# Two fp32r parts with two heads in two row groups, and exponentials over four and two PSUM banks in turn, in a two-layer attention kernel

## The diff under test

In both projections ACT writes the high part of q and k in fp32r straight from PSUM, squares from PSUM, and DVE makes the low part in one instruction from PSUM; the unrounded copy and the third part are gone. The parts are stored in device memory in four bytes an element, two parts instead of three bf16 ones. In `attend` a head takes 48 contraction rows plus one. Two heads of a unit lie in partitions 0 to 48 and 64 to 112 of one stack, and each has its own matmul on its own rows, into its own bank. Units are grouped two and one in turn where their widths agree: a wide group has banks 0 to 3 and one exponential over up to 2048 elements, a narrow group banks 4 and 5 and one over up to 1024. Scores are issued two groups ahead. The buffers of probabilities are nine instead of eight. The diff, with `row_max`, constants and semaphore counts of the projections left out:

```diff
@@ -49,8 +49,9 @@
 SUB = QT // P
 C = D // P
 HM = P // DK
-PARTS = 3
-ROWS = 6 * DK
+PARTS = 2
+ROWS = 3 * DK
+PAIR = P // 2
 VW = DK + 1
 SCALE = DK ** -0.5
 EPS = 1e-5
@@ -61,8 +62,8 @@
 ROOT_MAX = 2.0 ** 100
 MASK = -1e30
 MARGIN = 1 + 1 / 64
-NSC = 3
-NPR = 8
+BANKS = (0, 4)
+RING = 3
 N_BLOCKS = B * NT
 
 
@@ -71,12 +72,25 @@
     return (r + 1) * per + c
 
 
-def before(u, n, ring):
-
-    if u >= ring:
-        return u - ring + 1
-    last = max(v for v in range(n) if v % ring == u % ring)
-    return last + 1 - n
+def prior(i, n, ring):
+
+    return i - ring if i >= ring else max(v for v in range(n) if v % ring == i % ring) - n
+
+
+def wide_narrow(quads, off):
+
+
+    units = [(n, half) for n in range(len(quads)) for half in range(2)]
+    groups, u = [], 0
+    while u < len(units):
+        same = u + 1 < len(units) and off(*quads[units[u][0]]) == off(*quads[units[u + 1][0]])
+        take = 2 if len(groups) % 2 == 0 and same else 1
+        groups.append(units[u:u + take])
+        u += take
+    if len(groups) % 2:
+        i = max(i for i, group in enumerate(groups) if len(group) == 2)
+        groups[i:i + 1] = [[unit] for unit in groups[i]]
+    return groups
 
 
 def rounds(k, engine, n):
@@ -122,9 +136,9 @@
         self.unused, self.carried = self.sb("unused", [1, 192], F32), 0
         self.flag = self.sb("flag", [1, 2], I32)
 
-        self.qs = nc.dram_tensor("q_parts", [B, H, PARTS * DK, S], BF16).ap()
@@ -225,22 +239,19 @@
         sem = lambda name: k.sem(f"{name}_{layer}")
         self.sums = sb("sums", [P, 32], BF16)
         self.bias = sb("bias", [P, 4], F32)
-        self.qf = sb("qf", [P, 4, QT], F32)
-        self.part = sb("part", [P, 4, PARTS, QT], BF16)
-        self.rest = sb("rest", [P, 2, QT], F32)
@@ -299,19 +311,14 @@
     def act_tiles(self, act, r, t):
         nc, ps = self.k.nc, self.k.ps
         for n in range(4):
-            qf = self.qf[:, n, :]
             act.wait_ge(self.qk_ready, at(r, 4 * NT, 4 * t + n + 1))
 
-            act.wait_ge(self.split, at(r, 12 * NT, 12 * (t - 1) + 3 * n + 1))
+            act.wait_ge(self.stored_part[n], at(r, 32 * NT, 32 * t))
             bias = self.bias[:, n:n + 1] if self.layer == 2 else 0.0
-            nc.scalar.activation(qf, ps[:, n, :], ACT.Identity, bias=bias).then_inc(self.qk_copied, 1)
-            act.wait_ge(self.qk_copied, at(r, 4 * NT, 4 * t + n + 1))
-
-            act.wait_ge(self.stored_part[n], at(r, 48 * NT, 48 * t))
-            nc.scalar.activation(self.part[:, n, 0, :], qf, ACT.Copy).then_inc(self.part_ready, 1)
+            nc.scalar.activation(self.part[:, n, 0, :], ps[:, n, :], ACT.Identity, bias=bias).then_inc(self.part_ready, 1)
             if n == 0:
                 act.wait_ge(self.norm_ready, at(r, NT, t))
-            nc.scalar.activation(self.sq[:, n, :], qf, ACT.Square).then_inc(self.sq_ready, 1)
+            nc.scalar.activation(self.sq[:, n, :], ps[:, n, :], ACT.Square, bias=bias).then_inc(self.sq_ready, 1)
 
     def act_v(self, act, r, t):
         nc, ps = self.k.nc, self.k.ps
@@ -334,18 +341,17 @@
 
     def dve_split(self, dve, r, t):
 
-        nc = self.k.nc
+        nc, ps = self.k.nc, self.k.ps
         for n in range(4):
-            rest = self.rest[:, n % 2, :]
-            step = lambda c: at(r, 12 * NT, 12 * t + 3 * n + c)
+            high = self.part[:, n, 0, :].bitcast(F32)
             dve.wait_ge(self.part_ready, at(r, 4 * NT, 4 * t + n + 1))
 
-            dve.wait_ge(self.split, step(-3))
-            nc.vector.tensor_tensor(rest, self.qf[:, n, :], self.part[:, n, 0, :], ALU.subtract).then_inc(self.split, 1)
-            dve.wait_ge(self.split, step(1))
-            nc.vector.tensor_copy(self.part[:, n, 1, :], rest).then_inc(self.split, 1)
-            dve.wait_ge(self.split, step(2))
-            nc.vector.tensor_tensor(self.part[:, n, 2, :], rest, self.part[:, n, 1, :], ALU.subtract).then_inc(self.split, 1)
+            dve.wait_ge(self.sq_ready, at(r, 4 * NT, 4 * t + n + 1))
+            if self.layer == 2:
+                nc.vector.scalar_tensor_tensor(self.part[:, n, 1, :], ps[:, n, :], self.bias[:, n:n + 1], high, ALU.add,
+                                               ALU.subtract).then_inc(self.split, 1)
+            else:
+                nc.vector.tensor_tensor(self.part[:, n, 1, :], ps[:, n, :], high, ALU.subtract).then_inc(self.split, 1)
 
     def dve_norms(self, dve, r, t):
@@ -390,10 +396,10 @@
             dst = (k.qs, k.ks)[n // 2]
 
             alone(sp, k)
-            sp.wait_ge(self.split, at(r, 12 * NT, 12 * t + 3 * n + 3))
+            sp.wait_ge(self.split, at(r, 4 * NT, 4 * t + n + 1))
             for part in range(PARTS):
                 to = dst[bass.ds(r, 1), HM * (n % 2):HM * (n % 2) + HM, part * DK:(part + 1) * DK, t * QT:(t + 1) * QT]
-                sp.dma_start(to.rearrange("b h i s -> (b h) i s"), self.part[:, n, part, :]).then_inc(self.stored_part[n], 16)
+                sp.dma_start(to.rearrange("b h i s -> (b h) i s"), self.part[:, n, part, :].bitcast(F32)).then_inc(self.stored_part[n], 16)
 
     def sp_store_shift(self, sp, r):
         k = self.k
@@ -684,21 +685,32 @@
     causal = layer == 1
     quads = [(t, kb) for t in range(NT) for kb in range((t + 1) * SUB if causal else NKB)]
     NQ = len(quads)
-    NH = 2 * NQ
     last_quad = [max(n for n, (t, _) in enumerate(quads) if t == u) for u in range(NT)]
 
     last_of_chunk = [max(n for n, (_, kb) in enumerate(quads) if kb // SUB == c) for c in range(NT)]
     R = B * NG
     off = lambda t, kb: max(0, kb - SUB * t) * P if causal else 0
+
+
+    groups = wide_narrow(quads, off)
+    NI = len(groups)
+    group_of = {unit: i for i, group in enumerate(groups) for unit in group}
+    finished = [[n for n in range(NQ) if group_of[n, 1] == i] for i in range(NI)]
+    needed = [max(n for n, _ in group) for group in groups]
+
+    def slot(n, half):
+
+        i = group_of[n, half]
+        return i // 2 % RING * 3 + 2 * (i % 2) + groups[i].index((n, half))
     with ExitStack() as ctx:
         sb = lambda name, shape, dt: k.sb(f"{name}{layer}", shape, dt, ctx)
         sem = lambda name: k.sem(f"{name}_{layer}")
         if weights:
             weights.stage(ctx)
-        qst = sb("q_stack", [ROWS + 1, G, S], BF16)
-        kst = sb("k_stack", [ROWS + 1, G, S], BF16)
+        qst = sb("q_stack", [PAIR + ROWS + 1, G // 2, S], F32R)
+        kst = sb("k_stack", [PAIR + ROWS + 1, G // 2, S], F32R)
         vt = sb("v_keys", [P, NKB, G, VW], F32)
-        prob = sb("prob", [P, NPR, 2, QT], F32)
+        prob = sb("prob", [P, 3 * RING, 2, QT], F32)
         o_sb = sb("o_sb", [P, 2, QT], F32)
         rs = sb("rs", [P, 2, SUB, G], F32)
         o_n = sb("o_n", [P, 2, SUB, G, DK], F32)
@@ -728,28 +740,31 @@
 
         def load_q(sp, r, t):
 
-            for row, n in ((0, 3), (3 * DK, 2), (5 * DK, 1)):
-                src = qs_f[bass.ds(r * G, G), 0:n * DK, t * QT:(t + 1) * QT].rearrange("h i s -> i h s")
-                sp.dma_start(qst[row:row + n * DK, :, t * QT:(t + 1) * QT], src).then_inc(q_loaded[t], 16)
-            src = ms_f[bass.ds(r * G, G), t * QT:(t + 1) * QT].rearrange("(o h) s -> o h s", o=1)
-            sp.dma_start(qst[ROWS:ROWS + 1, :, t * QT:(t + 1) * QT], src).then_inc(q_loaded[t], 16)
+            cols = slice(t * QT, (t + 1) * QT)
+            for e in range(2):
+                base = e * PAIR + 1
+                for row, n in ((0, 2), (2 * DK, 1)):
+                    src = qs_f[e, bass.ds(r, 1), 0:n * DK, :, cols].rearrange("o i p s -> (o i) p s")
+                    sp.dma_start(qst[base + row:base + row + n * DK, :, cols].bitcast(F32), src).then_inc(q_loaded[t], 16)
+                src = ms_f[e, bass.ds(r, 1), :, cols]
+                sp.dma_start(qst[base - 1:base, :, cols].bitcast(F32), src).then_inc(q_loaded[t], 16)
 
         def load_kv(sp, r, c):
 
-            row = 0
-            for part, n in ((0, 3), (1, 2), (2, 1)):
-                for _ in range(n):
-                    src = ks_f[bass.ds(r * G, G), part * DK:(part + 1) * DK, c * QT:(c + 1) * QT].rearrange("h i s -> i h s")
-                    sp.dma_start(kst[row:row + DK, :, c * QT:(c + 1) * QT], src).then_inc(kv_loaded[c], 16)
-                    row += DK
+            cols = slice(c * QT, (c + 1) * QT)
+            for e in range(2):
+                base = e * PAIR + 1
+                for row, n in ((0, 1), (DK, 2)):
+                    src = ks_f[e, bass.ds(r, 1), 0:n * DK, :, cols].rearrange("o i p s -> (o i) p s")
+                    sp.dma_start(kst[base + row:base + row + n * DK, :, cols].bitcast(F32), src).then_inc(kv_loaded[c], 16)
             src = vs_f[bass.ds(r, 1), c * SUB:(c + 1) * SUB, :, :].rearrange("b n p e -> p (b n) e")
             sp.dma_start(vt[:, c * SUB:(c + 1) * SUB, :, :].rearrange("p n j e -> p n (j e)"), src).then_inc(kv_loaded[c], 16)
 
-        qs_f = k.qs.rearrange("b h i s -> (b h) i s")
-        ks_f = k.ks.rearrange("b h i s -> (b h) i s")
```

(139 more changed lines are left out.)

18 lines of the change are left out of this document (9 added, 9 removed).

## The computation

```python
scores = jnp.einsum('bhqk,bhsk->bhqs', q, k) * scale      # d_k = 16
scores = jnp.where(causal, scores, -inf)                  # layer 1 only
attn_out = jnp.einsum('bhqs,bhsk->bhqk', softmax(scores), v)
x = _layernorm(x + einsum('hdv,bhsv->bsd', o_w, attn_out))
...
combine = jnp.sum(one_hot(top_i, E) * top_g[..., None], axis=2)
expert_out = jnp.einsum('bsd,edf->bsef', x, W_experts) + b_experts
moe_out = jnp.einsum('bsef,bse->bsf', expert_out, combine)
x = _layernorm(x + attn_out2 + moe_out)
```

## Where the time went without the edit

| what | before |
|---|---|
| time, median of 3 runs | 4203.15 us (4202.99 to 4204.18) |
| span of the profiled execution | 4195.6 us |
| PE busy | 3980.8 us (95%) |
| ACT busy | 3381.8 us (81%) |
| DVE busy | 1240.5 us (30%) |
| ACT exponentials of `attend`, L894, all shapes | x3328, 3058.7 us |
| PE score matmuls, L824 | x6656, 1655.7 us |
| PE value matmuls, L838 | x13312, 1673.4 us |
| ACT copy of a part in a projection, L311 | x128, 80.8 us |
| DVE steps of the split, L344 and L348 | x128 each, 88.9 and 100.1 us |
| granted clock of PE, 2380 to 4190 us | 1.00 |
| granted clock of PE, 0 to 420 us | 0.90 |

### Its profile

One profiled execution on the slowest core, in us unless ns is written; L12 is line 12 of the kernel. 1 busy time (PEld: TensorE's weight loads), 2 busy tenths in 40 slices (PEclk: granted clock), 3 DMA queues, 4 the chain that ended last, 5 costly groups with the idle time before them and its releaser, 6 DMA issues. The chain is left out here.

```text
span 4195.6 us, 75015 instructions
## 1 busy us (share of the span) xinstructions
PE 3980.8 (95%) x24512; PEld 1436.5 (34%) x24512; DVE 1240.5 (30%) x3092; ACT 3381.8 (81%) x3899; POOL 158.9 (4%) x172
## 2 busy tenths in 40 slices
PE   6769999999999799999989999999999999999998
PEld 5522222222222277777732222222222222222222
DVE  6742222222222288988820001100010000100001
ACT  5659999999999622322269999999999999999998
POOL 3320000000000000000000000000000000000000
PEclk9889999999999899999999999999999999999999
DMA  6762112121212022222211101111111111101110
GB/s 161 185 145 55 52 49 58 45 59 43 63 40 60 21 73 62 71 57 72 55 48 36 32 24 33 42 32 32 36 32 32 36 32 32 42 25 32 32 32 21
DMA packets 323819, 218.81 MB, mean 52 GB/s; under 512 B 159880, under 2 KB 316432, under 8 KB 323664
## 3 DMA queue, kind: packets, MB, share of 16 engines
q1 hardware_dynamic: 320528, 205.68, 18.9%
q0 software_dynamic: 3136, 11.54, 0.9%
HBM read 140.04 MB, written 77.07 MB: 52 GB/s over the span
## 5 line engine op out<-in xcount | busy, mean ns | idle before, releaser
L894 ACT ACTIVATE prob<-ps 128x1024 f32<-128x1024 f32 (+3 forms) x3328 | 3058.7, 974 | 158.2 <-PE ps L824 127.9
L824 PE MATMUL ps<-q_stack,k_stack 97*128 97x512 bf16 (+3 forms) x6656 | 1655.7, 370 | 46.7 <-DMA q_stack<-minus_shift 45.2
L838 PE MATMUL ps<-prob,v_keys 128*17 128x512 f32 (+2 forms) x13312 | 1673.4, 574 | 23.2 <-DVE prob L911 21.7
L824 PEld LDWEIGHTS ps<-q_stack,k_stack 97*128 97x128 bf16 x6656 | 511.9, 98 | 1669.1 <-ACT prob L894 1220.5
L955 DVE COPY o_sb<-ps 128x512 f32<-128x512 f32 x128 | 88.5, 691 | 1742.7 <-PE ps L838 1742.7
L838 PEld LDWEIGHTS ps<-prob,v_keys 128*17 128x17 f32 x13312 | 220.8, 95 | 691.4 <-ACT prob L894 498.5
L911 DVE TENSOR_TENSOR prob<-prob,mask 128x256 f32<-128x256 f32 x512 | 208.6, 428 | 567.6 <-ACT prob L894 555.1
L1378 DVE SCALAR_TENSOR_TENSOR x<-ps,comb,x 128x256 f32<-128x256 f32 x464 | 223.4, 482 | 29.5 <-PE ps L94 8.9
L94 PE MATMUL ps<-we_high,x1t_high 128*128 128x512 f32 x512 | 212.1, 414 | 9.8 <-DVE x L1378 8.4
L94 PE MATMUL ps<-we_low,x1t_high 128*128 128x512 f32 x512 | 205.3, 401 | 0.0
L1235 ACT ACTIVATE x1t_high<-ps 128x512 fp32r<-128x512 f32 x32 | 17.4, 594 | 218.6 <-PE ps L1122 218.6
(11 more groups left out here) (125 smaller groups left out, 2102.9 us busy)
## 6 DMA issues: line engine op xcount, KB each, us to landing
k_stack<-k_parts SPq DMA_DIRECT2D x768, 64.0 KB, 2.2
q_parts<-part SPq DMA_DIRECT2D x192, 128.0 KB
k_parts<-part SPq DMA_DIRECT2D x192, 128.0 KB
q_stack<-q_parts SPq DMA_DIRECT2D x128, 192.0 KB
v_ones<-v SPq DMA_DIRECT2D x128, 136.0 KB, 4.7
v_keys<-v_ones SPq DMA_DIRECT2D x128, 136.0 KB, 2.4
q_stack<-q_parts SPq DMA_DIRECT2D x128, 128.0 KB
xt_raw<-in_xt SPq DMA_DIRECT2D x16, 512.0 KB, 5.0
```

The lines of the kernel that those rows point to most:

```text
L824: last = nc.tensor.matmul(ps[:, bank, w0:QT], kst[:, j, kb * P:(kb + 1) * P], qst[:, j, t * QT + w0:(t + 1) * QT], start=True, stop=True)
L838: last = nc.tensor.matmul(ps[32 * j:32 * j + VW, 6 + t % 2, w0:QT], vt[:, kb, j, :], prob[:, (2 * n + j // 2) % NPR, j % 2, w0:QT], start= ...
L894: nc.scalar.activation(prob[:, u % NPR, :, w0:QT], ps[:, sc:sc + 2, w0:QT], ACT.Exp, scale=SCALE).then_inc(probs_ready, 1)
```

## Forecast, written ahead of the run

The prediction took ACT and PE together to bound the kernel in layer 2. It summed 80 + 45 + 35 - 15 + 25 = 170 us off 4203, so 4033 us, range 3950 to 4140.

## Measured

Run time went up by 2.9%.

The kernel takes 4324.5 us, median of four runs (4321.79 to 4325.96), against 4203.66 us (4202.99 to 4204.9) measured beside it: a ratio of 1.0287, 95% interval 1.0272 to 1.0301. The change makes it slower by some 121 us.

A forecast was written before the change was run, and what follows sets the result against it.

The forecast's parts named there:

- a wide exponential saves 0.12 us of fixed cost, 125 us in both layers: ACT's exponentials: a wide one takes about 1.82 us, three units 2.79 instead of 2.91; saves 80 us in layer 2, 45 in layer 1.
- half of ACT's idle time comes back, 35 us, and the margin is thin, 15 us for small stalls: Both layers: freed PE returns perhaps half of ACT's idle time, 35 us; 15 us taken back because wide scores must fit 0.97 us.
- two heads in disjoint rows overlap; a wide group's scores take 0.5 to 0.8 us: PE's score matmuls: two heads run together, so a wide group's scores need 0.5 to 0.8 us, not 0.97.
- The rival that was named as the way to end slower: Scores: row groups do not overlap, each trio takes 3.05 us instead of 2.91, kernel near 4330 us; chance of slower 0.10.
- fewer passes and fewer stores in the projections give 25 us: Projections: fewer passes of ACT and DVE and fewer stores save some 25 us.

## Review

### Why the prediction was wrong

It forecast 4033 us with a range of 3950 to 4140; the kernel took 4324.5. Its sum had three kinds of terms: less busy time of ACT in the exponentials (125 us), less idle time of ACT (35 us given back, 15 taken for small stalls) and shorter projections (25 us). In the traces ACT's busy time in both layers fell by 138 us, its idle time there rose by 254, and the stages with the projections took 10 us more, which makes the 126 us between the traced spans. The step that failed is the idle time: forecast as 20 us less, measured as 254 us more.

**The main cause.** The alternation of four banks (a wide group) and two (a narrow one), each handed over as a whole group, is what costs. With the row groups and the two fp32r parts but every exponential over two banks, three pairs of banks in turn, the kernel took 4017.6 us; with the grouping alone, and q and k as before, 4599.9 us; before it was about 4200. The grouping adds 307 us to the row groups' kernel (4324.5 less 4017.6) and turns a gain of 182 us into a loss. By runs that remove it step by step: the wide exponential issued in two halves, and each half handed over by itself, brings 115 us (4324.5 to 4209.2; the two halves without the handover took 4374.7, so the handover is worth 166 us there); keeping two and one units in turn where widths differ, so that the diagonals of layer 1 have three pairs of banks in use and not two, brings 139 us (to 4070.3); the order of scores two groups ahead against three units ahead and what else still differs is the other 53 us (to 4017.6).

**How it costs.** PE can write the four banks of the next wide group only while the narrow exponential runs, 0.92 us. The scores take 0.66 us and some 0.12 us more until ACT starts, so they fit only if PE is free at once; each second time it is inside the values of a quad until 0.4 us later, and ACT waits 0.26 us. ACT's idle time in layer 2 went from 59 to 140 us, and to 40 us with the handover by halves. In layer 1 it went from 81 to 254 us. There the rule of equal widths makes single units in long rows (44 single against 18 wide groups a round), so that only two units are in flight; with two and one in turn throughout, and the handover by halves, it was 109 us.

**The step "a wide exponential saves 0.12 us of fixed cost, 125 us in both layers".** Its size held, but it is no gain of its own on top of the row groups. The 0.12 us was the difference between the busy time of a two-bank exponential (0.97 us) and its data (0.85 us), read in a kernel where PE had the scores ready only just in time. There the merging does save: with the grouping alone ACT's exponentials were busy 107 us less than before (2951.5 against 3058.7), 0.11 us for each of the 960 wide groups. But with the row groups alone, and no wide exponential, they were busy 144 us less (2915.2):

```profile
L914 ACT ACTIVATE prob<-ps 128x2048 f32<-128x2048 f32 (+5 forms) x2368 | 2951.5, 1298 | 667.3 <-PE ps L849 587.7
L888 ACT ACTIVATE prob<-ps 128x1024 f32<-128x1024 f32 (+3 forms) x3328 | 2915.2, 1130 | 115.5 <-PE ps L818 111.4
```

With the scores ready early, two-bank exponentials overlap and come 0.919 us apart; a wide and a narrow one together take 2.75 us, three of two banks 2.76. In layer 2 ACT was busy 1883.0 us with 1376 exponentials and 1882.6 us with 2048. So the 138 us of the change are the time that earlier scores save without merging, saved once and not twice. (The 45 us given to layer 1 were too many by the sum's own price: 288 wide groups at 0.12 us are 35.) The page "ScalarE: Activation LUTs" of the Trainium skill, in the section on what a table load costs, gives 186 ns plus 0.833 ns an element for one such instruction, an estimate of 1.04 us for 1024 elements and 1.89 for 2048; the means of 1.02 and 1.88 us here agree. The same section says that instructions back to back overlap by about 93 ns, an estimate of 0.95 us from one to the next; here it was 0.97 us with the scores just in time and 0.919 with the scores early.

**The step "half of ACT's idle time comes back, 35 us, and the margin is thin, 15 us for small stalls".** This is the step that failed. The place was named rightly and its size was wrong by more than ten times: ACT's idle time rose by 254 us (140 to 394 over both layers). The sum weighed the scores against the narrow exponential, but not the values that PE may be in the middle of, nor the diagonals of layer 1, where groups are single. Handing over by halves and keeping two and one in turn took back 254 us of the kernel's time (115 and 139), so these two are most of what the grouping costs.

**The step "two heads in disjoint rows overlap; a wide group's scores take 0.5 to 0.8 us".** It held: 0.66 us. The rival that was named as the way to end slower, that the row groups would not overlap, gave 4330 us, near the measured time by luck: the trace refutes its cause, and its price was too low as well. With the grouping and heads that do not overlap the kernel took 4599.9 us, and ACT waited 0.50 us before each wide exponential of layer 2, not the 0.25 of the rival.

**The clock, which the prediction left out.** In layer 1 PE spent 192 us at 1.2 GHz instead of 10. It often falls behind lulls in which PE waits for a wide exponential; the value matmuls of a quad then take 1.89 us instead of 1.05. With score matmuls repeated in just these lulls the kernel became 33 us faster, layer 1 by 25 us for 47 us less low clock. So the low clock costs something, and how much of layer 1's loss it is stays open. At that rate the 182 us more of it would be 97 us of the 137 by which layer 1 grew, an estimate. Against it stand two runs: with the handover by halves layer 1 had 98 us more low clock than in the change and was 19 us shorter, and with the row groups alone it had 83 us more than before and was 37 us shorter. Layer 2 had 34 us of it in all, so the clock can explain little of the 81 us by which ACT's idle time grew there. The page "TensorE: Matmul & The Clock Gate" of the Trainium skill, in its section on depth-cycling of PSUM queues, says of another kernel that short idle times between groups of matmuls, as banks are cycled, make the clock swing between its two levels; this trace agrees, with low stretches in every round of layer 1, 192 us in all.

**The step "fewer passes and fewer stores in the projections give 25 us".** It failed for layer 1 and held in part for layer 2: layer 1 starts 21 us later (296.0 against 274.6 us), and 19 us later with the row groups alone, while the stage between the layers is 11 us shorter (696.7 against 707.8). The likely cause of the first is that the projection waits for its stores, as the waits of ACT up to 290 us in the kernel after show (us in total, times, longest):

```profile
ACT part L318 <- DMA k_parts<-part: 54.3, 27, 3.7
ACT part L318 <- DMA q_parts<-part: 22.6, 18, 1.9
```

Before, the same two waits were 8.8 and 1.5 us. Two parts of four bytes are more than three of two, and the bytes written by the whole kernel went from 77 to 94 MB. No run changed the stores by themselves.

**What stays open.** The last 53 us between two-and-one handed over by units and three pairs three units ahead were not taken apart, nor how much of layer 1's loss is waits and how much is low clock, nor what holds the 82 to 93 us of low clock that remain in layer 1 of the two fastest kernels (4017.6 and 4070.3 us).

### What to carry to other kernels

Before merging instructions to save their fixed cost, ask whether the fixed cost is still there once their operands are ready early: read the spacing of neighbours in a stretch without waits, not in one where the producer is just in time. If another part of the change makes the operands early, the two savings may be the same time and must not be added. A double buffer of unequal halves gives the large half's producer only the time of the small half's consumer; count in it what that producer's queue does in between. Of a change with two halves, the one that relieves the co-limiting engine can carry the whole gain, so each half should be timed alone.

### What was not expected of the hardware

- Neighbouring exponentials on ACT overlap by 0.32 us when their inputs are ready: one lasts 1235 ns, the spacing is 919 ns. In the kernel before, one lasted 1021 ns at 970 ns of busy time each.
- A PE busy 2.42 us of 4 was followed by 3.6 us at a granted clock of 0.53, and behind the longest lull of a round the scores of the last block's fourth quad started at the low clock in 15 of 16 rounds.
- With 47 us less low clock layer 1 was 25 us shorter, though PE had more to do. Yet with the handover by halves 98 us more of it stood beside a layer 1 that was 19 us shorter: the time at the low clock does not by itself tell what it costs.
